# A gated graph network on one core: the final adds, the first loads and the first layer norms in another order

## The chip, the cores and the metric

The kernel runs on one core of one Trainium2 chip. The metric is the device time of one execution in microseconds; for several runs the median is given.

## The reference

```python
# x: (32, 512, 256) f32, adj: (32, 512, 512) int32, weight: (3, 256, 256), w_ih, w_hh: (768, 256)
def layernorm(x, eps=1e-5):
    return (x - mean(x)) / sqrt(var(x) + eps)

def gru_cell(inp, h):
    i_r, i_z, i_n = split(inp @ w_ih.T + b_ih, 3)
    h_r, h_z, h_n = split(h @ w_hh.T + b_hh, 3)
    r, z = sigmoid(i_r + h_r), sigmoid(i_z + h_z)
    n = tanh(i_n + r * h_n)
    return (1 - z) * n + z * h

A = (adj != 0)
h = maximum(layernorm(x), 0)
for i in range(3):
    m = einsum('bnd,de->bne', h, weight[i])
    h = gru_cell(einsum('bst,bsd->btd', A, m), h)
return x + h
```

## The kernel before

The 32 graphs go through the core in 16 pairs. A pair is six items: item q is layer q // 2 of graph q % 2. Pair 0 and pair 15 are written out, pairs 1 to 14 are a hardware loop on each engine. Every engine runs its own fixed list of instructions, and semaphores tie the lists together, so an instruction that waits holds back all that stands behind it on its engine.

Every matrix is held as the sum of two float16 parts (`_hi`, `_lo`), and a product is three matmuls (hi hi, hi lo, lo hi). The two halves of the nodes (t0, t1) are not multiplied separately: a scheme of seven products on sums of halves is used. Its sums over the state are `t_sb[0..3]` on VectorE (`t1_sum`, `t32_sum`, `t4_sum`, L701 to L717), its weight sums the forms (`make_forms`, L831, and the difference `s3` at L913). ScalarE makes the `_hi` parts and copies `a_ps` and `p_ps` out, GpSimd (POOL) makes the `_lo` parts.

One item on TensorE (from L964): aggregation `agg_ps` from `nat_hi`, `nat_lo` and `mask` (L981, L983); `m1` into `a_ps`; `hn_ps[0]`; `m5` into `p_ps`; `hn_ps[1]`; `in_ps[0]`; `u2` onto `b_ps`; `r1` onto `a_ps`; then, after a wait for `u4_ready`, `r2` onto `p_ps`; `u3` onto `b_ps`; `in_ps[1]`; and after a wait for `z2_ready`, `z1` onto `b_ps`. `r2` and `z1` need two sums by VectorE: the shared sum `p_ps = b_ps + m5_sb` (L788, releases `u4_ready`) and `z2_sb = b_ps + m5_sb` (L801, releases `z2_ready`).

One item on VectorE (from L758): `t32_sum`, `low_agg`, the new state of the item before (`renew`, L755), `t4_sum`; then extra work, depending on the item; the shared sum (L788); more extra work; `z2` (L801); the gates (`gate_n`, `pre_n`), `t1_sum` of the next item and `weigh`. The extra work ahead of the shared sum is `add_out` of the pair before at items 1 and 2 (two adds at L685 that make the output), `ln_statistics` of the next pair's graph m at items 2 and 3 (`ahead`), `make_mask` at items 4 and 5, and in pair 0 `make_forms` at items 1 and 3.

In pair 0 the second graph's layer norm runs inside item 0: `first_ln(1)` ahead of the shared sum, `ln_offset(0, 1)` behind it, `ln_center` and `ln_hi` on ScalarE behind the first `r_gate`, `ln_lo` on POOL behind `t_low(3)`.

SP issues all transfers in one queue. At the start: the weights of layer 0, w_ih in two parts, the other weights, w_hh, x of graph 0, the biases, adj of graph 0, x and adj of graph 1. In a pair: `turn_h0` (transposes of the two parts of the first state, after waiting for both), `turn_fin` (transposes of the last state), the loads of `adj`, the two stores of the pair before, and `turn_h` (transposes of the new state) of every item. Before the loop the weights are multiplied together (12 products, L1067), and a scale is found from the largest absolute weights (L858 to L897).

Of the kernel before, what the change touches and what calls it, by code (L numbers as in the profile page):

```python
# [43 lines left out]
def gnn_kernel(nc, x, adj, w_t, wih_t, whh_t, bih, bhh, out):  # L44
# [16 lines left out]
    with ctx:  # L61
# [237 lines left out]
        def _(sp):  # L299
# [15 lines left out]
            def turn_h0(p, m, first=False):  # L315

                sp.wait_ge(ln_hi_ready, graphs(p, m))
                sp.wait_ge(ln_lo_ready, graphs(p, m))
                if not first:
                    sp.wait_ge(z1_ready, items(p - 1, ITEMS - 2 + m))  # L320
                for nat, tr in ((nat_hi[m], hT_hi[m][0]), (nat_lo[m], hT_lo[m][0])):
                    sp.dma_start_transpose(tr[:, :, :].rearrange("p d (c i) -> p (d c) i", i=P),
                                           nat[:, :, :, :].rearrange("p d c i -> p (d c i)")
                                           ).then_inc(turned[m], 16)
# [23 lines left out]
            def pair(p, first=False, last=False):  # L348
# [5 lines left out]
                if not last:  # L354
                    for m in range(2):
                        sp.wait_ge(mask_ready, graphs(p, m))
                        load_adj(p + 1, m)
                if not first:
                    store(p - 1, 0)
                turn_h(p, 0)  # L360
                if not first:
                    store(p - 1, 1)
                turn_h(p, 1)
# [12 lines left out]
            for g in range(2):  # L376
                cols = slice(g * WCOLS, (g + 1) * WCOLS)
                sp.dma_start(wih_sb[:, :, cols], wih_v[:, :, cols]).then_inc(wih_loaded[g], 16)
            for l in range(1, LAYERS):
                sp.dma_start(w_sb[:, l, :, :], w_v[:, l, :, :]).then_inc(w_loaded, 16)  # L380
            sp.dma_start(whh_sb[:, :, :], whh_t.rearrange("(c p) g -> p c g", p=P)).then_inc(whh_loaded, 16)
            load_x(0, 0)
# [3 lines left out]
            load_x(0, 1)  # L386
# [12 lines left out]
        def _(pool):  # L399
# [60 lines left out]
            def item(p, q, first, last):  # L460
                l, m = q // 2, q % 2
                t_low(p, q, 1)
                if first and q == 0:
                    rstd(0, 1)
                t_low(p, q, 2)
                if not (first and q == 0):
                    state_lo(*before(p, q))
                t_low(p, q, 3)
                if l == 1 and not last:
                    rstd(p + 1, m)  # L470
                if first and q == 0:
                    ln_lo(0, 1)
# [25 lines left out]
            t1_low(0, 0)  # L498
            form_low(0, 2)
# [10 lines left out]
        def _(act):  # L510
# [41 lines left out]
            def item(p, q, first, last):  # L552
# [12 lines left out]
                t_high(p, q, 2)  # L565
                act.wait_ge(m5_ready, items(p, q))
# [14 lines left out]
                if first and q == 0:  # L581
                    ln_center(0, 1)
                    ln_hi(0, 1)
# [69 lines left out]
        def _(dve):  # L653
# [104 lines left out]
            def item(p, q, first, last):  # L758
                l, m = q // 2, q % 2
                ahead = l == 1 and not last  # L760
# [23 lines left out]
                if ahead:  # L784
                    dve.wait_ge(ln_stats, SC * graphs(p + 1, m))
# [22 lines left out]
                if ahead:  # L808
                    ln_offset(p + 1, m)
# [20 lines left out]

            def make_forms(l):  # L831

                wx = prod_sb[:, l, :, :]
                if l > 0:
                    dve.wait_ge(form_lo_ready, 3 * l)
                    dve.wait_ge(s3_lo_ready, 1)
                dve.scalar_tensor_tensor(out=form_sb[:, 0, :, :], in0=wx[:, :, D:2 * D], scalar=wx_scale[:, 0:1],
                                         in1=whh_sb[:, :, D:2 * D], op0=ALU.mult, op1=ALU.add).then_inc(form_ready, 1)
                dve.wait_ge(form_ready, 3 * l + 1)
                dve.tensor_tensor(form_sb[:, 1, :, :], form_sb[:, 0, :, :], whh_sb[:, :, 0:D],  # L840
# [268 lines left out]
```

## Time and profile before

| what | value |
|---|---|
| median of 3 runs | 1880.1 us (1866.57 to 1891.6) |
| profiled execution | 1882.45 us |
| its span | 1880.5 us |
| TensorE busy | 1772.4 us (94%), 12007 matmuls |
| VectorE busy | 1440.8 us (77%) |
| ScalarE busy | 1166.4 us (62%) |
| POOL busy | 1068.8 us (57%) |
| mean granted TensorE clock | 0.976 |

The profile lists the instructions of one execution. An engine's idle time stands in brackets with what ended it; a stretch shows how long each engine was busy in it and the granted clock of TensorE as a share of full speed. Times are in us from the start of the span unless they are marked ns. PE is TensorE, PEld its weight load, DVE VectorE, ACT ScalarE, POOL GpSimd, SP the engine that issues transfers.

### The profile page before, as it was taken

What the parts mean: (1) busy time and instruction counts of PE and PEld (TensorE: products, weight loads), DVE (VectorE), ACT (ScalarE), POOL (GpSimd) and SP (SyncE); (2) the same over time, 40 slices, a digit from 0 to 9 for tenths busy, and PEclk for the clock granted to TensorE, in tenths of its full rate; (3) what the DMA queues carried; (4) which work ended last, traced back from release to release, by engine and by line L of the source; (5) the groups of instructions that cost most, each with busy time, mean ns of one, the idle gap of its engine ahead of it and who ended that gap; (6) DMA issues with size and microseconds to landing.
All of it is one profiled execution on the core that took longest, in us unless ns stands there. A gap on an engine that the chain in (4) does not pass through costs nothing.

```text
span 1880.5 us, 32350 instructions
## 1 busy us (share of the span) xinstructions
PE 1772.4 (94%) x12007; PEld 1190.5 (63%) x12007; DVE 1440.8 (77%) x1919; ACT 1166.4 (62%) x2012; POOL 1068.8 (57%) x626
## 2 busy tenths in 40 slices
PE   8799999999899999999999999998999999999997
PEld 5566665666566666566666666665666665666665
DVE  6787878778587787878777778786787878777776
ACT  5676665765557666575665757655576565766655
POOL 3657465664556656566474655645556474665643
PEclk9999999999899999999999999998999999999999
DMA  4433333332333324232333242423424242332231
GB/s 140 99 71 92 78 67 101 73 95 67 67 103 73 95 72 107 56 88 80 93 86 88 60 109 67 100 67 57 112 68 101 67 95 72 78 89 67 46 79 45
DMA packets 337776, 153.57 MB, mean 82 GB/s; under 512 B 270656, under 2 KB 321088, under 8 KB 337728
## 3 DMA queue, kind: packets, MB, share of 16 engines
q1 hardware_dynamic: 337728, 152.88, 32.9%
q8 instruction: 36, 0.59, 0.1%
q14 instruction: 12, 0.10, 0.0%
HBM read 69.47 MB, written 16.78 MB: 46 GB/s over the span
## 4 chain that ended last, share of the span: by engine, by line
PE 67%; DVE 18%; issue 9%; ACT 5%; POOL 1%; DVEq 0%; DMA 0%; SPq 0%; POOLq 0%
PE agg_ps L981 6%; PE agg_ps L983 6%; DVE x_out L685 6%; PE b_ps L956 5%; PE b_ps L960 5%; PE b_ps L958 5%; PE p_ps L956 4%; PE p_ps L960 4%; PE p_ps L958 4%; PE hn_ps L940 3%; PE hn_ps L939 3%; PE hn_ps L941 3%; PE a_ps L956 3%; PE a_ps L958 3%; PE a_ps L960 3%
## 5 line engine op out<-in xcount | busy, mean ns | idle before, releaser
L439 POOL TENSOR_TENSOR t_lo<-t_sb,t_hi 128x512 f16<-128x512 f32 x288 | 437.1, 1532 | 315.7 <-ACT t_hi L538 315.7
L433 POOL TENSOR_TENSOR t_lo<-t_sb,t_hi 128x512 f16<-128x512 f32 x96 | 155.7, 1622 | 404.0 <-ACT t_hi L533 404.0
L981 PE MATMUL agg_ps<-mask,nat_hi 128*128 128x512 f16 x768 | 294.9, 384 | 13.1 <-issue 10.7
L983 PE MATMUL agg_ps<-mask,nat_lo 128*128 128x512 f16 x768 | 295.0, 384 | 0.0
L801 DVE TENSOR_TENSOR stage<-b_ps,stage 128x512 f32<-128x512 f32 x96 | 66.4, 691 | 296.3 <-PE b_ps L960 296.3
L427 POOL TENSOR_TENSOR hT_lo<-hT,hT_hi 128x1024 f16<-128x1024 f32 x95 | 232.8, 2450 | 15.2 <-ACT hT_hi L528 6.0
L538 ACT ACTIVATE t_hi<-t_sb 128x512 f16<-128x512 f32 x288 | 169.3, 619 | 81.7 <-DVE t_sb L711 81.5
L590 ACT ACTIVATE n_sb<-n_sb,bih_sb,gate_unscale 128x512 f32<-128x512 f32 x192 | 145.8, 806 | 79.5 <-DVE n_sb L736 79.5
L747 DVE TENSOR_TENSOR r_sb<-z_sb,r_sb 128x1024 f32<-128x1024 f32 x96 | 170.6, 1777 | 29.2 <-ACT z_sb L549 28.9
L956 PE MATMUL p_ps<-agg_hi,form_hi 128*128 128x256 f16 x384 | 111.7, 291 | 72.7 <-DVE p_ps L788 72.7
L755 DVE SCALAR_TENSOR_TENSOR hT<-n_sb,r_sb 128x1024 f32<-128x1024 f32 x96 | 178.4, 1858 | 0.0
L528 ACT ACTIVATE hT_hi<-hT 128x1024 f16<-128x1024 f32 x95 | 100.4, 1057 | 120.0 <-DVE hT L755 120.0
L543 ACT ACTIVATE r_sb<-p_ps,bsum,gate_unscale 128x256 f32<-128x256 f32 x192 | 97.8, 560 | 108.7 <-PE p_ps L960 108.7
L549 ACT ACTIVATE z_sb<-stage,bsum,gate_unscale 128x256 f32<-128x256 f32 x192 | 104.9, 593 | 95.3 <-DVE stage L801 95.3
L543 ACT ACTIVATE r_sb<-a_ps,bsum,gate_unscale 128x256 f32<-128x256 f32 x192 | 97.4, 557 | 99.7 <-PE a_ps L960 99.5
L939 PE MATMUL hn_ps<-hT_hi,wh_hi 128*128 128x512 f16 x384 | 145.8, 380 | 0.0
L940 PE MATMUL hn_ps<-hT_lo,wh_hi 128*128 128x512 f16 x384 | 145.8, 380 | 0.0
L941 PE MATMUL hn_ps<-hT_hi,wh_lo 128*128 128x512 f16 x384 | 145.7, 379 | 0.0
L729 DVE SCALAR_TENSOR_TENSOR n_sb<-hn_ps,bhn,r_sb 128x512 f32<-128x512 f32 x192 | 134.4, 742 | 2.7 <-ACT r_sb L543 2.7
L981 PEld LDWEIGHTS agg_ps<-mask,nat_hi 128*128 128x128 f16 x768 | 75.8, 99 | 94.7 <-issue 15.1
L742 DVE SCALAR_TENSOR_TENSOR r_sb<-n_sb,hT 128x1024 f32<-128x1024 f32 x96 | 117.7, 1226 | 23.6 <-ACT n_sb L590 20.1
L983 PEld LDWEIGHTS agg_ps<-mask,nat_lo 128*128 128x128 f16 x768 | 75.8, 99 | 85.9 <-issue 7.6
(150 smaller groups left out, 5229.7 us busy)
## 6 DMA issues: line engine op xcount, KB each, us to landing
adj_in<-adj SPq DMA_DIRECT2D x32, 1024.0 KB, 7.5
x_in<-x SPq DMA_DIRECT2D x32, 512.0 KB, 4.0
x_out<-x SPq DMA_DIRECT2D x32, 512.0 KB, 4.2
out<-x_out SPq DMA_DIRECT2D x32, 512.0 KB, 3.3
nat_hi<-hT_hi SPq DMA_TRANSPOSE x64, 3.1
nat_lo<-hT_lo SPq DMA_TRANSPOSE x64, 3.2
stage<-w_t SPq DMA_DIRECT2D x3, 256.0 KB, 4.8
stage<-wih_t SPq DMA_DIRECT2D x2, 384.0 KB, 4.4
```

Source lines behind the costliest of these rows:

```text
L427: pool.tensor_tensor(hT_lo[m][(l + 1) % 2][:, :, :], hT[m][:, :, :], hT_hi[m][(l + 1) % 2][:, :, :], ALU.subtract).then_inc(h_lo_ready, 1)
L439: pool.tensor_tensor(t_lo[:, k, :, :], t_sb[:, k, :, :], t_hi[:, k, :, :], ALU.subtract).then_inc(t_lo_ready, 1)
L543: act.activation(r_sb[:, j, t * HN:(t + 1) * HN], src[:, j, :], ACT.Sigmoid, bias=bsum[:, j:j + 1], scale=gate_unscale[:, 0:1]).then_inc(d ...
L755: dve.scalar_tensor_tensor(out=hT[m][:, :, :], in0=n_sb[:, :, :], scalar=H_SCALE, in1=dif_sb[:, :, :], op0=ALU.mult, op1=ALU.subtract).the ...
L939: pe.matmul(dst, w_hi[:, d, :], x_hi[:, d, :], start=d == 0, stop=False)
L940: pe.matmul(dst, w_hi[:, d, :], x_lo[:, d, :], start=False, stop=False)
L941: last = pe.matmul(dst, w_lo[:, d, :], x_hi[:, d, :], start=False, stop=d == DC - 1)
L956: pe.matmul(dst[:, c, :], w_hi[:, d, cols], x_hi[:, d, :], start=start and c == 0 and d == 0, stop=False, skip_group_check=True)
L958: pe.matmul(dst[:, c, :], w_hi[:, d, cols], x_lo[:, d, :], start=False, stop=False, skip_group_check=True)
L960: last = pe.matmul(dst[:, c, :], w_lo[:, d, cols], x_hi[:, d, :], start=False, stop=d == DC - 1, skip_group_check=True)
L981: pe.matmul(agg_ps[:, j, :], nat_hi[m][:, j, c, :], mask[m][:, c, :], start=c == 0, stop=False)
L983: mm = pe.matmul(agg_ps[:, j, :], nat_lo[m][:, j, c, :], mask[m][:, c, :], start=False, stop=c == SC - 1)
```

## The change

- VectorE: `add_out` at items 1 and 2 stands behind the shared sum and not ahead of it. The statistics of the next pair's first graph move from item 2 to item 0 (item 1 in pair 0); those of the second graph stay at item 3. POOL's `rstd` moves with them.
- SP: `turn_h(p, 0)` and `turn_h(p, 1)` go ahead of the stores of the pair before. `turn_h0` waits for each part by itself, ahead of that part's transpose. At the start x of graph 0 is loaded third, ahead of the later weights, and x of graph 1 ahead of the biases and of adj.
- Start of the first pair: VectorE takes the first graph's statistics between the weight maxima, the second graph's behind the scales; the three forms are made one by one between other work, and `s3` ahead of `t1_sum`. ScalarE centres the first graph after five copies of products rather than eight, and the second graph ahead of the copy of `m5`. POOL's `rstd` and `ln_lo` of the second graph come sooner. TensorE makes `hn_ps[1]` of the first item ahead of `m5`.

```diff
@@ SP: turn_h0
-                sp.wait_ge(ln_hi_ready, graphs(p, m))
-                sp.wait_ge(ln_lo_ready, graphs(p, m))
                 if not first:
                     sp.wait_ge(z1_ready, items(p - 1, ITEMS - 2 + m))
-                for nat, tr in ((nat_hi[m], hT_hi[m][0]), (nat_lo[m], hT_lo[m][0])):
+                for done, nat, tr in ((ln_hi_ready, nat_hi[m], hT_hi[m][0]), (ln_lo_ready, nat_lo[m], hT_lo[m][0])):
+                    sp.wait_ge(done, graphs(p, m))
                     sp.dma_start_transpose(...)
@@ SP: pair
+                turn_h(p, 0)
                 if not first:
                     store(p - 1, 0)
-                turn_h(p, 0)
+                turn_h(p, 1)
                 if not first:
                     store(p - 1, 1)
-                turn_h(p, 1)
@@ SP: first loads
+            load_x(0, 0)
             for l in range(1, LAYERS):
                 sp.dma_start(w_sb[:, l, :, :], w_v[:, l, :, :]).then_inc(w_loaded, 16)
             sp.dma_start(whh_sb[:, :, :], whh_t.rearrange("(c p) g -> p c g", p=P)).then_inc(whh_loaded, 16)
-            load_x(0, 0)
+            load_x(0, 1)
             sp.dma_start(bih_sb[:, :], bih).then_inc(b_loaded, 16)
             sp.dma_start(bhh_sb[:, :], bhh).then_inc(b_loaded, 16)
             load_adj(0, 0)
-            load_x(0, 1)
             load_adj(0, 1)
@@ POOL: item
                 t_low(p, q, 1)
+                t_low(p, q, 2)
                 if first and q == 0:
-                    rstd(0, 1)
-                t_low(p, q, 2)
-                if not (first and q == 0):
+                    ln_lo(0, 1)
+                else:
                     state_lo(*before(p, q))
                 t_low(p, q, 3)
-                if l == 1 and not last:
-                    rstd(p + 1, m)
-                if first and q == 0:
-                    ln_lo(0, 1)
+                if q in (1 if first else 0, 3) and not last:
+                    rstd(p + 1, q // 2)
@@ POOL: start
             t1_low(0, 0)
+            rstd(0, 1)
             form_low(0, 2)
@@ ACT: item
                 t_high(p, q, 2)
+                if first and q == 0:
+                    ln_center(0, 1)
+                    ln_hi(0, 1)
                 act.wait_ge(m5_ready, items(p, q))
                 act.activation(m5_sb, p_ps[:, :, :], ACT.Copy).then_inc(m5_copied, 1)
...
                 r_gate(a_ps, 0, r1_sig)
-                if first and q == 0:
-                    ln_center(0, 1)
-                    ln_hi(0, 1)
@@ ACT: start
-            for n in range(8):
+            for n in range(5):
                 copy_product(n)
             ln_center(0, 0)
             ln_hi(0, 0)
+            for n in range(5, 8):
+                copy_product(n)
             act.wait_ge(scales_ready, 4)
...
-            copy_product(8)
             act.wait_ge(wh_scaled, 1)
             act.activation(wh_hi[:, :, :], whh_sb[:, :, :], ACT.Copy).then_inc(wh_hi_ready, 1)
-            for n in range(9, WPRODS):
+            split_form(0, 0)
+            for n in range(8, WPRODS):
                 copy_product(n)
-            split_form(0, 0)
+            split_form(0, 1)
             split_layer(0)
+            split_form(0, 2)
             t1_high(0, 0)
-            split_form(0, 1)
-            split_form(0, 2)
@@ DVE: item
-                ahead = l == 1 and not last
+                ahead = q in (1 if first else 0, 3) and not last
+                g = q // 2
...
                 t4_sum(p, q)
                 if start:
-                    first_ln(1)
-                if q in (1, 2) and not first:
-                    add_out(p - 1, q - 1)
+                    ln_offset(0, 1)
                 if ahead:
-                    dve.wait_ge(x_loaded[m], loads(p + 1))
-                    ln_statistics(m)
+                    dve.wait_ge(x_loaded[g], loads(p + 1))
+                    ln_statistics(g)
...
                 dve.tensor_tensor(p_ps[:, :, :], b_ps[:, :, :], m5_sb, ALU.add).then_inc(u4_ready, 1)
                 if ahead:
-                    ln_mean_var(m)
-                    dve.wait_ge(ln_aggr, SC * graphs(p + 1, m))
-                    ln_eps(m)
+                    ln_mean_var(g)
+                    dve.wait_ge(ln_aggr, SC * graphs(p + 1, g))
+                    ln_eps(g)
+                if q in (1, 2) and not first:
+                    add_out(p - 1, q - 1)
                 if start:
-                    ln_offset(0, 1)
                     dve.wait_ge(adj_loaded[1], 16)
                     make_mask(1)
@@ DVE: start (first_ln becomes first_statistics and first_mean, make_forms a loop of make_form)
+            first_statistics(0)
+            first_mean(0)
             dve.wait_ge(w0_loaded, 16)
             dve.wait_ge(w_loaded, 16 * (LAYERS - 1))
             dve.tensor_reduce(wmax[:, 0:1], w_sb ...)
+            ln_offset(0, 0)
             dve.wait_ge(whh_loaded, 16)
             dve.tensor_reduce(wmax[:, 2:3], whh_sb ...)
-            first_ln(0)
...
-            ln_offset(0, 0)
...
+            first_statistics(1)
+            dve.wait_ge(prod_copied, PER_LAYER)
+            dve.wait_ge(wh_scaled, 1)
+            make_form(0, 0)
+            dve.wait_ge(prod_ready, 2 * PER_LAYER)
+            make_form(0, 1)
             dve.wait_ge(adj_loaded[0], 16)
             make_mask(0)
             dve.wait_ge(wh_hi_ready, 1)
             dve.tensor_tensor(wh_lo[:, :, :], whh_sb[:, :, :], wh_hi[:, :, :], ALU.subtract).then_inc(wh_lo_ready, 1)
             dve.wait_ge(prod_ready, WPRODS)
-            dve.wait_ge(prod_copied, PER_LAYER)
-            make_forms(0)
+            make_form(0, 2)
+            first_mean(1)
+            dve.tensor_tensor(form_sb[:, 3, :, :], ...).then_inc(s3_ready, 1)
             t1_sum(0, 0)
             split_layer_lo(0)
-            dve.tensor_tensor(form_sb[:, 3, :, :], ...).then_inc(s3_ready, 1)
@@ PE: item
+                if start:
+                    candidate(hn_ps[1] ...).then_inc(hn_ready, 1)      # ahead of m5 into p_ps
...
```

## Rows read from the trace of the kernel before

**Rows 1.** Waits of TensorE: engine line <- releaser: us in total, times, longest
```profile
PE p_ps L956 <- DVE p_ps L788: 72.7, 32, 3.8
PE agg_ps L981 <- issue: 10.7, 4, 3.9
PE p_ps L956 <- POOL t_lo L433: 6.9, 2, 4.7
PE agg_ps L981 <- POOL nat_lo L451: 2.5, 2, 1.7
PE a_ps L956 <- DMA hT_lo<-nat_lo: 1.9, 1, 1.9
PE b_ps L948 <- DMA hT_lo<-nat_lo: 1.6, 1, 1.6
```

**Rows 2.** Stretches: length, busy us of each engine, granted clock, DMA share, GB/s
```profile
911.70:965.10 53.40, 53.40 (x373) 36.38 (x372) 42.07 (x59) 38.51 (x67) 33.11 (x20) 1.00 0.35 79
1002.30:1025.00 22.70, 19.66 (x126) 12.93 (x125) 17.93 (x30) 11.00 (x19) 9.89 (x7) 0.92 0.27 69
488.04:514.76 26.72, 21.69 (x126) 12.91 (x125) 12.43 (x17) 11.79 (x20) 13.90 (x8) 0.81 0.28 47
1012.20:1101.00 88.80, 87.40 (x605) 58.98 (x603) 70.58 (x92) 59.89 (x104) 53.82 (x31) 1.00 0.33 82
```

**Rows 3.** VectorE in order of time, pair 8: start, us, instruction, [idle before <-releaser]
```profile
949.46 0.70 DVE L788 TENSOR_TENSOR p_ps<-b_ps,stage 128x512 f32<-128x512 f32 x1
...
967.26 0.70 DVE L788 TENSOR_TENSOR p_ps<-b_ps,stage 128x512 f32<-128x512 f32 x1 [1.45 <-PE b_ps L960]
971.19 0.69 DVE L801 TENSOR_TENSOR stage<-b_ps,stage 128x512 f32<-128x512 f32 x1 [3.23 <-PE b_ps L960]
...
983.53 3.57 DVE L685 SCALAR_TENSOR_TENSOR x_out<-ln_y,x_out 128x512 f32<-128x512 f32 x2
987.03 0.68 DVE L788 TENSOR_TENSOR p_ps<-b_ps,stage 128x512 f32<-128x512 f32 x1
...
1006.45 1.39 DVE L656 BATCH_NORM_STATS2 ln_st<-x_in 128x6 f32<-128x256 f32 x4
1008.03 0.70 DVE L788 TENSOR_TENSOR p_ps<-b_ps,stage 128x512 f32<-128x512 f32 x1 [0.19 <-DVE ln_st L656]
...
1013.24 0.69 DVE L801 TENSOR_TENSOR stage<-b_ps,stage 128x512 f32<-128x512 f32 x1 [4.03 <-PE b_ps L960]
```

**Rows 4.** Line L685 over the whole span: duration ns min/median/max, first and last start
```profile
L685 DVE SCALAR_TENSOR_TENSOR x_out<-ln_y,x_out x62: 680/1047/2615, 181.4 to 1869.9; 128x512 f32<-128x512 f32 x62
```

**Rows 5.** POOL in order of time, items 0 and 1 of pair 8
```profile
968.46 1.16 POOL L439 TENSOR_TENSOR t_lo<-t_sb,t_hi 128x512 f16<-128x512 f32 x1
...
971.65 2.13 POOL L421 TENSOR_TENSOR hT<-hT_hi,hT_lo 128x1024 f32<-128x1024 f16 x1
...
984.25 2.30 POOL L427 TENSOR_TENSOR hT_lo<-hT,hT_hi 128x1024 f16<-128x1024 f32 x1 [0.23 <-ACT hT_hi L528]
```

**Rows 6.** TensorE in order of time, first matmul of z1 in item 2
```profile
1014.34 0.27 PE L956 MATMUL b_ps<-t_hi,wx_hi 128*128 128x256 f16 x1
```

**Rows 7.** VectorE: shared sum of pair 1, item 0, and of pair 15, item 5
```profile
165.15 0.70 DVE L788 TENSOR_TENSOR p_ps<-b_ps,stage 128x512 f32<-128x512 f32 x1 [1.45 <-PE b_ps L960]
...
1862.25 0.70 DVE L788 TENSOR_TENSOR p_ps<-b_ps,stage 128x512 f32<-128x512 f32 x1 [1.45 <-PE b_ps L960]
```

**Rows 8.** Pair 0: DMA rate in 40 slices to 30 us; ScalarE; shared sums
```profile
GB/s 0 0 96 262 263 318 354 345 348 355 381 399 345 363 351 399 388 380 365 358 381 382 374 139 5 0 0 0 0 0 0 22 161 18 181 233 145 206 345 109
...
19.48 1.06 ACT L521 ACTIVATE nat_hi<-ln_y 128x1024 f16<-128x1024 f32 x1
...
42.88 0.70 DVE L788 TENSOR_TENSOR p_ps<-b_ps,stage 128x512 f32<-128x512 f32 x1 [0.73 <-PE b_ps L960]
...
71.27 0.69 DVE L788 TENSOR_TENSOR p_ps<-b_ps,stage 128x512 f32<-128x512 f32 x1
```

**Rows 9.** Waits of SP's queue: line <- releaser: us in total, times, longest
```profile
SPq L320 <- PE b_ps L960: 87.7, 30, 3.2
```

More of the change, by code:

```diff
@@ L784, in item @@
                 if ahead:
-                    dve.wait_ge(ln_stats, SC * graphs(p + 1, m))
+                    dve.wait_ge(ln_stats, SC * graphs(p + 1, g))
                 dve.wait_ge(u2_ready, items(p, q))
@@ L808, in item @@
                 if ahead:
-                    ln_offset(p + 1, m)
+                    ln_offset(p + 1, g)
                 if (q < ITEMS - 1 or not last) and not start:
@@ L829, in split_layer_lo @@
                                          op1=ALU.subtract).then_inc(wx_lo_ready, 1)
-            def make_forms(l):
[L833 to L840, printed above, removed]
-                                  ALU.subtract).then_inc(form_ready, 1)
-                dve.wait_ge(form_ready, 3 * l + 2)
-                dve.scalar_tensor_tensor(out=form_sb[:, 2, :, :], in0=wx[:, :, 0:D], scalar=wx_scale[:, 0:1],
-                                         in1=form_sb[:, 1, :, :], op0=ALU.mult, op1=ALU.subtract).then_inc(form_ready, 1)
@@ L846, in first_ln, with make_form @@
-            def first_ln(m):
-                dve.wait_ge(x_loaded[m], 16)
-                ln_statistics(m)
+            def make_form(l, k):
+                wx = prod_sb[:, l, :, :]
+                if k > 0:
+                    dve.wait_ge(form_ready, 3 * l + k)
+                if k == 0:
+                    dve.scalar_tensor_tensor(out=form_sb[:, 0, :, :], in0=wx[:, :, D:2 * D], scalar=wx_scale[:, 0:1],
+                                             in1=whh_sb[:, :, D:2 * D], op0=ALU.mult,
+                                             op1=ALU.add).then_inc(form_ready, 1)
+                elif k == 1:
+                    dve.tensor_tensor(form_sb[:, 1, :, :], form_sb[:, 0, :, :], whh_sb[:, :, 0:D],
+                                      ALU.subtract).then_inc(form_ready, 1)
+                else:
+                    dve.scalar_tensor_tensor(out=form_sb[:, 2, :, :], in0=wx[:, :, 0:D], scalar=wx_scale[:, 0:1],
+                                             in1=form_sb[:, 1, :, :], op0=ALU.mult,
+                                             op1=ALU.subtract).then_inc(form_ready, 1)
@@ L850, in first_ln, with first_mean @@
+            def make_forms(l):
+                dve.wait_ge(form_lo_ready, 3 * l)
+                dve.wait_ge(s3_lo_ready, 1)
+                for k in range(FORMS - 1):
+                    make_form(l, k)
+            def first_mean(m):
                 dve.wait_ge(ln_stats, SC * (m + 1))
@@ L853, in first_ln, with first_statistics @@
                 ln_eps(m)
+            def first_statistics(m):
+                dve.wait_ge(x_loaded[m], 16)
+                ln_statistics(m)
             for g in range(2):
@@ L908, in _ @@
             dve.wait_ge(prod_ready, WPRODS)
-            dve.wait_ge(prod_copied, PER_LAYER)
-            make_forms(0)
+            make_form(0, 2)
+            first_mean(1)
+            dve.tensor_tensor(form_sb[:, 3, :, :], whh_sb[:, :, 0:D], whh_sb[:, :, D:2 * D],
+                              ALU.subtract).then_inc(s3_ready, 1)
             t1_sum(0, 0)
             split_layer_lo(0)
-            dve.tensor_tensor(form_sb[:, 3, :, :], whh_sb[:, :, 0:D], whh_sb[:, :, D:2 * D],
-                              ALU.subtract).then_inc(s3_ready, 1)
             dve.wait_ge(biases_ready, 2)
@@ L1001, in item @@
                           hl[:, :, :]).then_inc(hn_ready, 1)
-                if not start:
+                if start:
+                    candidate(hn_ps[1][:, :], wh_hi[:, :, 2 * D + P:3 * D], wh_lo[:, :, 2 * D + P:3 * D],
+                              hh[:, :, :], hl[:, :, :]).then_inc(hn_ready, 1)
+                else:
                     pe.wait_ge(r2_sig, halves(*before(p, q), DC - 1))
@@ L1010, in item @@
                     pe.wait_ge(gated, halves(*before(p, q), 1))
-                candidate(hn_ps[1][:, :], wh_hi[:, :, 2 * D + P:3 * D], wh_lo[:, :, 2 * D + P:3 * D], hh[:, :, :],
-                          hl[:, :, :]).then_inc(hn_ready, 1)
+                    candidate(hn_ps[1][:, :], wh_hi[:, :, 2 * D + P:3 * D], wh_lo[:, :, 2 * D + P:3 * D],
+                              hh[:, :, :], hl[:, :, :]).then_inc(hn_ready, 1)
                 pe.wait_ge(agg_hi_ready, halves(p, q, DC - 1))
```

## The prediction

> **What bounds the kernel now.** I read three things, in this order. The waits of TensorE come first [rows 1]: one of them, p_ps at L956 on the VectorE sum at L788, makes 72.7 us in 32 times. That is `r2`, the product which accumulates onto `p_ps` and can't start before `p_ps = b_ps + m5_sb` (the shared sum) is written. The stretches by engine come next [rows 2]: in 53.40 us in the middle of a pair TensorE is busy for 53.40 us at full granted clock, so outside these waits TensorE alone sets the pace; a stretch with the wait has it busy for 19.66 of 22.70 us at a granted clock of 0.92. Last is the order on VectorE around the wait [rows 3]. One item takes 967.26 - 949.46 = 17.80 us from shared sum to shared sum. At item 1 of a pair the two final adds (L685, 3.57 us) stand ahead of the sum, and the next sum comes 987.03 - 967.26 = 19.77 us after the last; at item 2 the two adds and four statistics instructions (1.39 us) stand ahead of it, and the distance is 21.00 us.
>
> **The final adds behind the sum.** What these waits cost over the kernel needs no guess about clocks: it is the excess over 17.80 us per item. The shared sum of pair 1, item 0 starts at 165.15 us, that of pair 15, item 5 at 1862.25 [rows 7]: 1697.10 us for 89 items, against 89 x 17.80 = 1584.2. Of the excess of 112.9 us, two items are something else: TensorE stands in agg_ps with no releaser shown ("issue" [rows 1]), and the first of the two takes 26.72 us at a granted clock of 0.81 [rows 2]; twice 26.72 - 17.80 is 17.8 us, which this change doesn't touch. The rest, 95.1 us over 15 pairs (6.3 each), comes from the 30 items with adds ahead of the sum: the waits, and the matmuls at 1.2 GHz behind the longer ones. If the sum no longer waits for the adds, all 95.1 us goes.
>
> Where do the adds go? Behind the sum, ahead of the second sum (`z2`, L801). There VectorE idles 3.23 us [rows 3]. One add alone takes 680 ns; its median is 1047 and its longest 2615 ns [rows 4]. The long ones lie over POOL's instructions: at item 1 POOL's hT_lo ends at 984.25 + 2.30 = 986.55 [rows 5] and the two adds at 983.53 + 3.57 = 987.10 [rows 3], so an add that meets a POOL instruction ends 0.55 us after it. At the new place (taken from item 0, where no add stands) POOL ends hT_lo at about 968.5, when its t_lo of 1.16 us starts [rows 5]. The first add then ends at 968.5 + 0.55 = 969.05; t_lo waits for that and ends near 970.1; the second add ends near 970.6, ahead of 971.19. So I take the adds as hidden, by 0.6 us. From both sides: without any meeting they take 1.36 us; at the longest row each, 5.2 us, the second sum would be 967.9 + 5.2 - 971.2 = 1.9 us late. TensorE needs that sum at `z1`, 1014.34 - (1013.24 + 0.69) = 0.41 us after it is done [rows 3, 6], so the worst case costs 1.5 us in each of 30 items, 45 us.
>
> The Trainium skill, "SBUF — State Buffer", section "Who interferes with whom", says that a VectorE instruction with two SBUF inputs and a GpSimd one that reads SBUF lock each other out for a whole instruction, and that whoever is first holds the lock. The durations above agree (2615 against 680 ns). By the rule alone, without the turn-taking that the rows show, each add could lose a whole POOL instruction, and that would be the worst case just priced.
>
> **The statistics.** Those of graph 0 of the next pair move from item 2 to item 0, ahead of the sum there, where VectorE idles 1.45 us [rows 7]; four take 1.39, so they fit by 0.06. If they missed by as much as 0.5 us, the slack of the sum before `r2` would take most of it; I price this at nothing (0 to 0.3 us a pair, 0 to 4 in all). On POOL, `rstd` (about 1 us) now stands ahead of `fin_sum` and of `sum_h0` at item 0, so the state sum that ended at 971.65 + 2.13 = 973.8 [rows 5] ends near 974.8. The `t1` sum, which starts about 974.3, then starts some 0.6 us late, and queued behind it on VectorE are `weigh` and the next item's `t` sums. They had 1.45 us before the next shared sum (the idle time of item 0, which item 1 has too once the adds are gone). So nothing; beyond 1.45 us late each us costs one per pair, 15 in all.
>
> **Turns and stores.** SP waits last for z1 in `turn_h0` of the loop (87.7 us in 30 times [rows 9]), so separate waits for the two parts bring nothing there. The turns of the new state pass the stores in SP's queue: they go out earlier, and the stores have a whole item. Zero.
>
> **The start.** Outside the shared sum TensorE waits in pair 0 for t_lo 6.9 us, nat_lo 2.5, turned parts 1.6 and 1.9 [rows 1]: 12.9 us. The loads go through SP's queue in order, at some 360 GB/s [rows 8]: x (0.5 MB) goes ahead of 1.28 MB of weights, so it comes some 3.5 us sooner and the weights about 1.5 us later. VectorE gives `ln_nb` before the last weight maximum, and ScalarE centres after five product copies, so nat_hi, which starts at 19.48 [rows 8], starts near 15, and its turn, the state sum and t1 follow some 4 to 5 us earlier. The scale chain is delayed by 0.5 us (weights later) and the last products with it, so the first aggregation starts about when it did (22.7). The second graph's statistics come forward into VectorE's idle time at the start, so its nat_lo and turned parts are there when TensorE asks. Of the 12.9 us I leave these: 0.9 us for agg_lo and t_lo of item 0; 1.2 for `m5_copied`, which now queues on ScalarE behind the centring and nat_hi of graph 1; 0.8 for t1 of graph 1 (all three my estimates, from laying the durations end to end). And item 1 of pair 0 gets 1.3 us of statistics ahead of its late sum (behind three forms, 71.27 in [rows 8]). 12.9 - 2.9 - 1.3 = 8.7 us. Bounds: 4 (half the waits stay) and 13 (none does).
>
> **Sum.** 95.1 + 8.7 = 103.8 us. The profiled execution has a span of 1880.5 and a time of 1882.45, so 1.95 us lie around it: 1880.5 - 103.8 + 1.95 = 1778.65, about 1779 us. The median of the runs shown, 1880.1, is 2.4 us lower than the profiled run, and the runs differ by up to 25.
>
> **Rivals.**
> - The adds still cost something. In their new place they meet POOL's hT_lo, t_lo and ln_y one after the other and take up to 5.2 us; `z2` is late, and TensorE waits ahead of `z1` instead of `r2`. For it speaks the longest add of 2615 ns; against it, that in the old place an add got in between two POOL instructions and POOL was the one to wait. It gives at most 45 us back: 1779 + 45 = 1824. Chance 0.09.
> - The two items with "issue" waits vanish or come oftener: -18 or +9 us, 1761 or 1788. Within the forecast's range.
> - The state sum of item 0 is late by more than its slack because POOL now holds `rstd`, and rstd waits on VectorE. At 2 us over the slack, 30 us: 1809. Against it, `ln_eps` is done about 1.3 us behind the sum, while POOL is still in t_lo. Chance 0.04.
> - Slower: the clock. Unbroken work could bring the granted clock down for long. TensorE at 1.2 GHz for T us loses T/2, so 208 us at 1.2 GHz eat the whole gain and 283 us make it slower by 2%: 1918. For it speaks only that the longest unbroken stretch here is about 90 us; against it, that the clock was 1.00 through it (1012.20 to 1101.00 in [rows 2]), and that the low stretches follow waits. Chance 0.03. The Trainium skill, "TensorE: Matmul & The Clock Gate", section "Part 1: The HAM clock gate", lets the clock fall after idling and adds that one or two busy cores never trip the current limit; no run here shows the latter.
>
> **How the numbers follow.** Forecast 0.84, adds 0.09, state sum 0.04, clock 0.03. The forecast's own range: the start's bounds (-4 to +5), the "issue" items (-18 to +9), the median against the profiled run (-2): 1758 to 1797. From 1758 to 1800 it holds 8 in 10. The forecast (0.84), the adds (0.09) and half of the state sum's chance (0.02) lie below 1842 and are faster by over 2%: 0.95. The other half, a state sum over 4 us late beyond its slack, would lie within 2%, about what a measurement of this kernel can tell from no change: 0.02. Slower: 0.03.
>
> **What would show it.** In the new profile the wait p_ps L956 on the shared sum should be gone but for two in pair 0; the distance from sum to sum should be 17.80 us at all six items; the adds should take 2.5 to 2.9 us a pair and end before the second sum, whose idle time should shrink to about 0.6 us; granted clock 1.00 in the loop outside the "issue" items; first shared sum near 37 us, second near 61 to 63. It is wrong if TensorE waits for z2 at L801, if p_ps still waits in items 0 to 2, or if the clock falls without a wait before it.

## The result, and the profile after

| | before | changed |
|---|---|---|
| median | 1880.1 us (4 runs) | 1774.4 us (4 runs, 1764.2 to 1775.5) |
| profiled execution, span | 1880.5 us | 1772.3 us |
| TensorE busy | 94% | 98% |
| mean granted clock | 0.976 | 0.992 |

The ratio is 0.943, with an interval of 0.936 to 0.950; taken again on another chip, 0.943 (0.940 to 0.946). The change is faster by 5.7%. The prediction was 1779 us with a range of 1758 to 1800. Here and below a ratio leaves out executions over 1.5% above the fastest of the same kernel, while a median counts every execution.

The waits of TensorE in the changed kernel (engine line <- releaser: us in total, times, longest); the first two answer to the first two of [rows 1], and line numbers have shifted between the two kernels, so that the shared sum is L788 before and L786 here:

```profile
PE p_ps L974 <- DVE p_ps L786: 9.4, 3, 4.3
PE agg_ps L999 <- issue: 6.1, 3, 3.8
PE p_ps L974 <- POOL t_lo L432: 3.2, 2, 2.4
```

The 72.7 us on the shared sum have become 9.4, all in pair 0. VectorE around the sum, items 0 to 2 of pair 8, to be laid beside [rows 3] (start, us, instruction, idle before it):

```profile
906.18 1.39 DVE L655 BATCH_NORM_STATS2 ln_st<-x_in 128x6 f32<-128x256 f32 x4
907.78 0.70 DVE L786 TENSOR_TENSOR p_ps<-b_ps,stage 128x512 f32<-128x512 f32 x1 [0.21 <-PE b_ps L978]
...
925.51 0.70 DVE L786 TENSOR_TENSOR p_ps<-b_ps,stage 128x512 f32<-128x512 f32 x1 [1.27 <-PE b_ps L978]
926.12 3.01 DVE L684 SCALAR_TENSOR_TENSOR x_out<-ln_y,x_out 128x512 f32<-128x512 f32 x2
929.44 0.69 DVE L800 TENSOR_TENSOR stage<-b_ps,stage 128x512 f32<-128x512 f32 x1 [0.32 <-PE b_ps L978]
...
943.31 0.70 DVE L786 TENSOR_TENSOR p_ps<-b_ps,stage 128x512 f32<-128x512 f32 x1 [1.45 <-PE b_ps L978]
943.92 2.75 DVE L684 SCALAR_TENSOR_TENSOR x_out<-ln_y,x_out 128x512 f32<-128x512 f32 x2
947.24 0.69 DVE L800 TENSOR_TENSOR stage<-b_ps,stage 128x512 f32<-128x512 f32 x1 [0.57 <-PE b_ps L978]
```

The sums stand 925.51 - 907.78 = 17.73 and 17.80 us apart; it was 19.77 and 21.00. Each sum is now started by TensorE's own product (`<-PE b_ps`), so VectorE is no longer late. The two adds lie between the two sums and leave 0.32 and 0.57 us of idle time ahead of the second.

Three stretches of the changed kernel (length, busy us of each engine, granted clock, DMA share, GB/s):

```profile
160.03:1754.06 1594.03, 1588.23 (x11038) 1080.54 (x11036) 1284.87 (x1728) 1055.68 (x1831) 972.36 (x561) 1.00 0.34 85
1014.60:1100.00 85.40, 85.40 (x598) 58.37 (x597) 69.86 (x97) 57.67 (x102) 49.55 (x30) 1.00 0.38 98
1100.00:1130.94 30.94, 25.14 (x149) 15.11 (x147) 17.30 (x23) 14.05 (x23) 17.20 (x10) 0.83 0.25 40
```

The first runs from the shared sum of pair 1, item 0 to that of pair 15, item 5: 1594.03 us for 89 items. 89 x 17.80 = 1584.2; the rest, 9.8 us, is nearly all one "issue" item, in which TensorE stands at the aggregation with no releaser shown. That item lies in the third stretch. In the second TensorE is busy for all of 85.40 us.

The account of the 108.2 us between the two spans: 1697.10 - 1594.03 = 103.1 us lie between those two sums. Two "issue" items before and one after are 17.8 (as the prediction took them, 26.72 twice) against 9.8 us of it; so 95 us are the adds' and 8 us are chance, since the number of such items varies between executions of one kernel (last section). The start (165.15 against 160.03) is 5.1 us. The end is the same. The profile of the kernel with the start alone (below), whose loop is that of before without an "issue" item, confirms the 95: it takes 1680.5 us for the same 89 items, 96 more than 1584.5.

### The profile page after: what moved, and what is told of

It reads as the page before. It is cut to its first block, busy times and chain, and to the rows that moved or that the text cites. A ratio compares the mean times of both kernels' runs of the same rounds, so it can differ in the third digit from the quotient of the medians.

```text
span 1772.3 us, 32350 instructions
## 1 busy us (share of the span) xinstructions
PE 1741.6 (98%) x12007; PEld 1182.3 (67%) x12007; DVE 1418.9 (80%) x1919; ACT 1164.0 (66%) x2012; POOL 1068.9 (60%) x626
## 4 chain that ended last, share of the span: by engine, by line
PE 95%; DVE 3%; issue 1%; ACT 1%; POOL 0%; DVEq 0%; POOLq 0%; ACTq 0%
PE agg_ps L999 9%; PE agg_ps L1001 9%; PE b_ps L974 7%; PE b_ps L976 7%; PE b_ps L978 7%; PE p_ps L974 5%; PE p_ps L978 5%; PE p_ps L976 5%; PE a_ps L974 5%; PE a_ps L976 5%; PE a_ps L978 5%; PE hn_ps L959 5%; PE hn_ps L958 5%; PE hn_ps L957 5%; PE in_ps L959 2%; PE in_ps L958 2%
## 5 line engine op out<-in xcount | busy, mean ns | idle before, releaser
L426 POOL TENSOR_TENSOR hT_lo<-hT,hT_hi 128x1024 f16<-128x1024 f32 x95 | 226.0, 2379 | 15.3 <-ACT hT_hi L526 6.6
L721 DVE SCALAR_TENSOR_TENSOR agg_lo<-agg_ps,agg_hi 128x512 f16<-128x512 f32 x192 | 123.0, 682 | 0.0
L974 PE MATMUL p_ps<-agg_hi,form_hi 128*128 128x256 f16 x384 | 105.8, 276 | 9.4 <-DVE p_ps L786 9.4
```

Of the source, the lines that this page charges most:

```text
L426: pool.tensor_tensor(hT_lo[m][(l + 1) % 2][:, :, :], hT[m][:, :, :], hT_hi[m][(l + 1) % 2][:, :, :], ALU.subtract).then_inc(h_lo_ready, 1)
L974: pe.matmul(dst[:, c, :], w_hi[:, d, cols], x_hi[:, d, :], start=start and c == 0 and d == 0, stop=False, skip_group_check=True)
```

## Experiments: which edit makes the gain in the loop

Four kernels, on one chip beside the kernel before (median 1877.3 us there).

**The adds alone.** The kernel before with

```diff
-                if q in (1, 2) and not first:          # ahead of the shared sum
-                    add_out(p - 1, q - 1)
...
+                if q in (1, 2) and not first:          # behind it, after ln_eps
+                    add_out(p - 1, q - 1)
```

> The kernel before with one edit: the final adds behind the shared sum; stores still ahead of the turns in SP's queue. In the trace of before the turned lo part of item 0's state lands at 992.86 us and the aggregation of item 2 starts at 993.00, with the store released by the adds in front of the turn. Theory (the order of stores and turns carries part of the change): with the sum on time the aggregation could start at about 991.4, while store and turn now go out some 1.1 us later, so TensorE waits about 2.6 us for the turned part at items 2 and 3 of each of 15 pairs, 78 us: 1880 - 95 + 78 = about 1863 us. Rival (what the prediction said: the order of stores and turns is worth nothing): 1785 us, no wait at the aggregation.

Measured: 1878.0 us, a ratio of 0.999 (0.995 to 1.004). The adds' edit by itself gains nothing. TensorE's waits say where the gain went:

```profile
PE agg_ps L981 <- DMA nat_lo<-hT_lo: 81.1, 30, 3.9
PE p_ps L956 <- DVE p_ps L786: 7.3, 2, 3.8
```

The wait at the shared sum is gone but for pair 0, and 81.1 us in 30 times have taken its place: the aggregation of items 2 and 3 waits for the turned lo part of the state. SP's queue in that kernel, pair 8, item 1, whose shared sum starts at 994.70 us and whose adds end at 998.14:

```profile
994.70 0.70 DVE L786 TENSOR_TENSOR p_ps<-b_ps,stage 128x512 f32<-128x512 f32 x1 [1.45 <-PE b_ps L960]
995.31 2.83 DVE L685 SCALAR_TENSOR_TENSOR x_out<-ln_y,x_out 128x512 f32<-128x512 f32 x2
...
998.17 0.38 SPq L313 DMA_DIRECT2D out<-x_out  x1
998.60 1.75 SPq L332 DMA_TRANSPOSE nat_hi<-hT_hi  x1
1000.39 1.48 SPq L332 DMA_TRANSPOSE nat_lo<-hT_lo  x1
```

The store waits for the adds, and both turns stand behind the store although the state was ready. In the changed kernel the same three go out in the other order, beside a sum at 925.51 us:

```profile
924.83 1.24 SPq L331 DMA_TRANSPOSE nat_hi<-hT_hi  x1
927.04 1.23 SPq L331 DMA_TRANSPOSE nat_lo<-hT_lo  x1
929.15 0.39 SPq L313 DMA_DIRECT2D out<-x_out  x1
```

The lo part's turn is issued 1000.39 - 994.70 = 5.7 us after the sum in the one and 1.5 us after it in the other. The aggregation comes 6.3 us after the sum when nothing holds it, and a turn takes 3.2 us to land, so the first is 5.7 + 3.2 - 6.3 = 2.6 us late; 81.1 / 30 is 2.7. The waits were forecast rightly (78 us); the median is 15 us above the 1863 because the forecast had no term for the clock behind these waits (next lines).

**The adds and the turns.** The same with

```diff
+                turn_h(p, 0)
                 if not first:
                     store(p - 1, 0)
-                turn_h(p, 0)
+                turn_h(p, 1)
                 if not first:
                     store(p - 1, 1)
-                turn_h(p, 1)
```

> The kernel before with two edits: the final adds behind the shared sum, and the turns of items 0 and 1 ahead of the stores. Theory: these two are the whole gain of the loop, as the statistics that stay ahead of item 2's sum (1.39 us) fit into 1.45 us of idle time there: about 1785 us, items 17.80 us apart. Rival (the statistics had to move): item 2 stays 0.6 to 1.4 us late, 1794 to 1806 us.

Measured: 1775.1 us, ratio 0.949 (0.944 to 0.955); in its profile the 14 pairs of the loop take 106.82 us each, as in the changed kernel, and TensorE waits for nothing in them. From the shared sum of pair 1, item 0 to that of pair 15, item 5 the adds alone (first line) and the adds with the turns (second line) show:

```profile
167.89:1863.87 1695.98, 1609.56 (x11038) 1082.15 (x11037) 1276.54 (x1732) 1064.26 (x1831) 974.64 (x561) 0.99 0.33 80
167.83:1752.33 1584.50, 1584.50 (x11038) 1079.86 (x11037) 1275.54 (x1732) 1055.86 (x1831) 981.78 (x561) 1.00 0.35 86
```

In the second TensorE is busy for all of 1584.50 us at full clock. In the first the same 11038 matmuls take 25 us longer at a granted clock of 0.99, and TensorE waits for 86 us (81.1 for the turns, the rest in one "issue" item). Item 2 with the statistics still in it:

```profile
949.65 1.39 DVE L656 BATCH_NORM_STATS2 ln_st<-x_in 128x6 f32<-128x256 f32 x4
951.24 0.70 DVE L786 TENSOR_TENSOR p_ps<-b_ps,stage 128x512 f32<-128x512 f32 x1 [0.19 <-PE b_ps L960]
952.37 2.24 DVE L685 SCALAR_TENSOR_TENSOR x_out<-ln_y,x_out 128x512 f32<-128x512 f32 x2
955.11 0.69 DVE L801 TENSOR_TENSOR stage<-b_ps,stage 128x512 f32<-128x512 f32 x1 [0.50 <-PE b_ps L960]
```

The statistics fit ahead of the sum with 0.19 us to spare and the adds behind it with 0.50. So these two edits are the whole gain of the loop. The adds are worth nothing without the turns; the next two kernels show that the turns are worth nothing without the adds. The separate waits of `turn_h0`, which this kernel lacks, are worth nothing either: its pairs take the same 106.82 us.

**The statistics alone.** The kernel before with the first graph's statistics at item 0 in the loop:

```diff
-                ahead = l == 1 and not last
+                ahead = q in (2 if first else 0, 3) and not last
+                g = 1 if q == 3 else 0
```

> The kernel before with the statistics of the next pair's first graph at item 0 instead of item 2 (pair 0 as it was); the adds stay ahead of the sum. Theory: items 1 and 2 are both late by the adds alone, as pair 15 of before is, where no statistics stand (19.78 and 19.41 us apart, then 17.45: 3.2 us a pair); against 6.4 a pair in the loop that is 3.1 x 14 = 43 us: about 1837 us. Rival (the adds alone cost as much as adds and statistics, since the low clock comes with any wait): no gain, 1880 us.

Measured: 1829.2 us, ratio 0.978 (0.972 to 0.983). That is 48 us between the medians and 42 by the ratio, where 43 were forecast. Most pairs of the loop before take about 113.3 us and these take 110.2, which is 3.1 x 14 = 43. 110.2 is still 3.4 above the 106.8 of six items, and TensorE still waits for the sum:

```profile
PE p_ps L957 <- DVE p_ps L789: 51.8, 32, 3.5
```

So the statistics' move is worth 42 to 48 us while the adds stand ahead of the sum, and nothing once they stand behind it. The two gains don't add up: both take the same wait.

**The adds put back.** The changed kernel with `add_out` ahead of the shared sum.

> The changed kernel with one edit undone: the final adds ahead of the shared sum again. Theory: 15 pairs x 3.2 us = 49 us more, about 1823 us, p_ps waiting on the shared sum in 30 more items. Rival (the adds are only part, start and statistics carry the gain): at most 20 us more, 1794 us.

Measured: 1816.1 us, ratio 0.972 (0.966 to 0.977); its pairs take 110.24 us against 106.82, 15 x 3.4 = 51 us, and TensorE waits 55.1 us for the sum in 33 times. The forecast of 49 us holds: the median is 42 us above the changed kernel's 1774.4, and 51 above its 1765.0 of the last experiment, where most executions seem free of "issue" items. In the loop this kernel and the last one (statistics moved, turns behind the stores) differ in SP's order and waits alone, and their pairs take the same 110.2 us: the turns' move alone is worth nothing while the adds stand ahead. This closes the loop: adds ahead and statistics in item 2 cost 6.3 us a pair, adds ahead alone 3.4, statistics alone 0.

## Experiments: how much room there is behind the sum

The changed kernel with further VectorE instructions behind the adds, on constant data and with an unused result (the output is untouched):

```diff
                     add_out(p - 1, q - 1)
+                    for k in range(n):
+                        dve.bn_stats(extra[:, k, :], whh_sb[:, 0, 0:256])
```

Two more (n = 2):

> The changed kernel with two more VectorE instructions (statistics on constant data, result unused, 0.35 us each, no second SBUF input) behind the final adds at items 1 and 2 of every later pair. Theory (room behind the sum is the idle time before the second sum plus 0.41 us): 0.7 us against 0.32 + 0.41 at item 1 and 0.57 + 0.41 at item 2: no change, 1774 us, items still 17.8 us apart. Rival (the second sum has no slack before z1): 0.35 and 0.1 us a pair, 7 us more.

Measured: 1766.5 us, ratio 0.945 (0.943 to 0.948). The profile is of the longest of its five executions, 1791.9 us, with three "issue" items; the 11 pairs of the loop without one still take 106.8 us. Eight more (n = 8):

> The same with eight more instructions (2.7 us) at each of the two items. Theory: the second sum is late and TensorE waits at z1: 2.7 - 0.73 = 1.9 us at item 1 and 2.7 - 0.98 = 1.7 at item 2, 3.6 x 15 = 54 us more, about 1828 us; the wait is b_ps on the second sum, not p_ps. Rival (the prediction's slack is too small and VectorE's later idle time takes it): under 20 us more.

Measured: 1823.4 us, ratio 0.977 (0.974 to 0.979), 57 us above the kernel with two more on the same chip. The wait is where it was expected:

```profile
PE b_ps L977 <- DVE stage L803: 51.6, 30, 1.8
```

1.72 us each, against 1.9 and 1.7 forecast; the pairs take 110.67 us, 3.85 more, against 3.6. So the room behind the sum is the idle time ahead of the second sum and about 0.4 us more, and past it, as far as these 2.7 us reach, every us on VectorE is about one on TensorE. The changed kernel stands 0.7 us from that point at item 1.

## Experiments: the start

**The start alone.** The changed kernel with the loop as before (adds ahead of the sum, stores ahead of turns, statistics at items 2 and 3).

> The changed kernel with the loop as before: final adds ahead of the shared sum, stores ahead of the turns, statistics of the next pair's first graph at item 2 (item 1 in pair 0). Only the start and pair 0 are changed. Theory: the start is worth what the profiles show to pair 1's first shared sum, 165.2 against 160.0, 5 to 8 us: 0.3 to 0.4% faster than before, and items 1 and 2 cost their 6.4 us a pair. Rival (the start is worth nothing by itself): 1.00 of before.

Measured: 1861.1 us against 1870.7, ratio 0.996 (0.994 to 0.999): 0.36%, 6.7 us (the medians are 9.6 apart). Its pairs take 112.9 to 114.5 us, as those of before do. Pair 1 begins at 160.46 us, and the stretch to the shared sum of pair 15, item 5 holds no "issue" item:

```profile
160.46 0.70 DVE L788 TENSOR_TENSOR p_ps<-b_ps,stage 128x512 f32<-128x512 f32 x1 [1.45 <-PE b_ps L978]
160.46:1840.97 1680.51, 1615.05 (x11038) 1089.04 (x11037) 1307.39 (x1732) 1057.01 (x1831) 974.93 (x561) 0.98 0.33 81
```

Against the 1584.50 us of the adds with the turns that is 96.0 us: 65.5 us of waits for the sum and 30.6 us of slower matmuls. So these waits cost half as much again as they last.

Over all profiles pair 1 begins at 165.2 to 167.9 us with the start as before (four kernels) and at 160.0 to 162.2 with the changed one (six kernels), 5.7 us between the means. The edits of the start (loads, and the orders on VectorE, ScalarE, POOL and TensorE) were not taken apart; which of them carries this stays open.

**The copy of m5 first.** The changed kernel's pair 0 has its first two shared sums at 41.39 and 64.60 us (42.88 and 71.27 before, [rows 8]). Ahead of the first ScalarE does this:

```profile
37.63 2.08 ACT L513 ACTIVATE ln_y<-x_in,ln_nb,ln_rs 128x256 f32<-128x256 f32 x4 [2.27 <-DVE ln_nb L671]
39.74 1.06 ACT L519 ACTIVATE nat_hi<-ln_y 128x1024 f16<-128x1024 f32 x1
40.70 0.58 ACT L568 ACTIVATE stage<-p_ps 128x512 f32<-128x512 f32 x1
```

The last is the copy of m5 which the sum needs. The edit:

```diff
-                if first and q == 0:
-                    ln_center(0, 1)
-                    ln_hi(0, 1)
                 act.wait_ge(m5_ready, items(p, q))
                 act.activation(m5_sb, p_ps[:, :, :], ACT.Copy).then_inc(m5_copied, 1)
+                if first and q == 0:
+                    ln_center(0, 1)
+                    ln_hi(0, 1)
```

> The changed kernel with ScalarE's copy of m5 ahead of the second graph's centring in item 0 of pair 0. Theory (the first shared sum, at 41.39 us and not the predicted 37, waits for that copy): first shared sum at about 39.6 us, everything behind it 1.7 us earlier, pair 1 at 158.3 instead of 160.0; in the median under 2 us. Rival (TensorE is late by itself there): first sum unmoved or the gain is lost at the second graph's aggregation.

Measured: 1765.1 us, ratio 0.948 (0.942 to 0.953). The first sum moved as the theory said and nothing came of it, as the rival said:

```profile
39.77 0.70 DVE L786 TENSOR_TENSOR p_ps<-b_ps,stage 128x512 f32<-128x512 f32 x1 [1.59 <-PE b_ps L978]
...
160.74 0.70 DVE L786 TENSOR_TENSOR p_ps<-b_ps,stage 128x512 f32<-128x512 f32 x1 [0.21 <-PE b_ps L978]
```

The second sum is at 64.35 us in this kernel and at 64.60 in the changed one. VectorE's statistics and forms ahead of it, which run without a gap from 59.02 us on in the changed kernel, set it, not the first sum.

**VectorE's work of pair 0 behind the sum.** The previous kernel with, in pair 0 (abridged),

```diff
-                if ahead: ln_statistics(g)                       # ahead of the shared sum, items 1 and 3
-                if first and q % 2 == 1: make_forms(l + 1)       # the same
...
+                if ahead and first: ln_statistics(g)             # behind it
+                if first and q in (0, 2): make_forms(q // 2 + 1)
...
-                if first and q in (1, 2): split_layer_lo(q)      # behind it already
+                if first and q in (1, 3): split_layer_lo((q + 1) // 2)
```

> The previous kernel with, in pair 0, the statistics of the next pair behind the shared sum of items 1 and 3, the forms of layer 1 and 2 behind the shared sum of items 0 and 2, and the lo part of the weights behind that of items 1 and 3. Theory (what is left of the waits in pair 0 is VectorE's work ahead of the shared sum at items 1 and 3, 4.5 and 3.7 us with low clock behind): items 17.8 to 18.9 us apart in pair 0, pair 1 at about 148 us instead of 160, 12 us less: about 1762 us. Rival (the work is only late at the second sum instead): gain under 4 us.

Measured: 1757.1 us, ratio 0.941 (0.938 to 0.943), and pair 1 begins at

```profile
154.04 0.70 DVE L783 TENSOR_TENSOR p_ps<-b_ps,stage 128x512 f32<-128x512 f32 x1 [0.21 <-DVE ln_st L655]
```

that is 6 us sooner than in the changed kernel, half of the 12 forecast. What remains in pair 0 is in its waits:

```profile
PE b_ps L977 <- DVE stage L803: 2.7, 2, 2.2
PE p_ps L977 <- POOL t_lo L432: 2.4, 1, 2.4
PE p_ps L977 <- DVE p_ps L783: 0.4, 1, 0.4
```

The forms behind the sum of item 0 now delay the second sum, so part of the wait went from `r2` to `z1`, as the rival had it for all.

To see whether the difference stands, both kernels once more on one chip:

> The changed kernel, unedited, beside the next one on the same chip. Expected 1764 to 1775 us, by whether an item with TensorE waiting at the aggregation for nothing shown falls into it.

> The kernel with pair 0's statistics, forms and lo parts behind the shared sum and the copy of m5 first, once more. Theory: 6 to 7 us faster than the changed kernel, as pair 1 starts at 154.0 and not 160.0: 1757 us. Rival (the earlier difference was that of the odd items): as the changed kernel.

Measured: 1765.0 us for the changed kernel (ratio 0.943, 0.940 to 0.946) and 1757.7 for the other (0.941, 0.938 to 0.945). The intervals against the kernel before overlap; the medians are 7.3 us apart, and so are the fastest runs (1764.4 and 1757.0). Pair 1 begins at 160.8 and 152.6 us in the two profiles. That is 0.4% on top of the change, less than one "issue" item (last section) can move a single execution.

## Why the prediction was right, point by point

The profiled execution came out 4.5 us below the forecast, and two errors of opposite sign are in that: one "issue" item fewer than the prediction kept took 8 us off, and the start gave 3.6 us less than the 8.7. That they nearly cancel is luck. The large term is not: it was forecast from the sums of one trace and measured twice (103.1 - 8 = 95 us in the changed kernel, 96 us against the loop of the start alone). The ends of the stated range, 1758 and 1797, don't follow from the bounds named for them, which add up to 1755 and 1793; the result lies inside either.

**The adds behind the sum, 95.1 us.** Right in size and in kind. The items are 17.80 us apart; the excess of 1594.03 us over 89 items is 9.8 us, and nearly all of it is the one "issue" item. The two experiments that leave only the adds ahead of the late sums cost 3.4 us a pair.

**Where the adds go, hidden by 0.6 us.** Right: 3.01 and 2.75 us where 2.7 was worked out, with 0.32 and 0.57 us left, no wait at `z1`. The way in which it was worked out holds to 0.01 us: each add ends 0.55 us after the POOL instruction that it met. At item 1 of pair 8 the adds of 1.44 and 1.64 us end at 927.56 and 929.13, and the two POOL instructions end at 927.01 and 928.57:

```profile
924.88 2.13 POOL L426 TENSOR_TENSOR hT_lo<-hT,hT_hi 128x1024 f16<-128x1024 f32 x1 [0.23 <-ACT hT_hi L526]
926.97 1.60 POOL L438 TENSOR_TENSOR t_lo<-t_sb,t_hi 128x512 f16<-128x512 f32 x1
```

The figure for item 1 was 0.3 us short because hT_lo ends 1.50 us after the start of the sum there and 1.24 us after it at item 0, from which the prediction took its rows. The slack of 0.41 us at `z1` was measured with eight more instructions, and the forecast from it held to within 0.2 us an item. The rival of the adds that still cost something is out for this kernel, but it is close: 0.7 us more at item 1 would begin to cost.

The Trainium skill, "SBUF — State Buffer", section "Who interferes with whom", states the exclusive lock between an add and a POOL instruction. The trace agrees with the lock (an add takes 0.68 us alone and up to 1.64 in the new place). It doesn't bear out the reading that every POOL instruction in turn could go first: VectorE and POOL took turns, and two adds that met three POOL instructions took 3.0 us, not 5.2. POOL's third, ln_y, was the one to wait and took 2.57 us instead of 2.12.

**The statistics, nothing.** Right, for more than the reason given. At item 0 they fit with 0.21 us to spare (907.78 above). They would have fitted at item 2 too, so once the adds are behind the sum the move is not needed.

**Turns and stores, "zero".** This step failed, though the total did not show it. The edit was costed as one that brings nothing, and what it covers was not named: with the adds later, the store in SP's queue is later, and the turns behind it too. Without the edit the whole gain of the loop is lost (1878 us), 81 us as waits of TensorE at the aggregation and the rest as slower matmuls behind them. The prediction did say that the turns "go out earlier"; it should have asked what happens to them if they don't, as it moved the end of the adds, which the store ahead of the turns waits for, from the start of the sum (987.10 against 987.03 in [rows 3]) to 3.4 us behind it. That the edit stood in the change all the same is what saved the total.

**The start, 8.7 us.** The right mechanism, sized too high: 5.1 us between the two profiles, 6.7 us with the start alone. The waits fell in kind as said (nat_lo and the turned parts gone, t_lo from 6.9 to 3.2, where 1.7 had been left; a wait of 1.5 for the first sum came in, where 1.2 had been left). From the second shared sum to pair 1 the kernels before and changed show:

```profile
71.27:165.15 93.88, 89.60 (x610) 60.39 (x611) 77.68 (x106) 64.39 (x110) 58.24 (x35) 0.98 0.26 58
64.60:160.03 95.43, 91.14 (x611) 61.17 (x612) 76.52 (x105) 64.38 (x110) 58.38 (x35) 0.96 0.25 56
```

So the second sum came 6.7 us sooner, and 1.5 us of that went again behind it, where the granted clock was lower (0.96 against 0.98) and the matmuls took 1.5 us longer. The prediction had no term for the clock there. The first sum came at 41.4 us and not near 37. The durations that were laid end to end were those of undisturbed instructions, but the start is where VectorE and POOL now work side by side. POOL's state sum and, on VectorE, the lo part of w_hh and the third form in the changed kernel:

```profile
24.09 3.63 POOL L420 TENSOR_TENSOR hT<-hT_hi,hT_lo 128x1024 f32<-128x1024 f16 x1
```

```profile
23.03 2.71 DVE L925 TENSOR_TENSOR wh_lo<-whh_sb,wh_hi 128x1536 f16<-128x1536 f32 x1
25.66 2.61 DVE L843 SCALAR_TENSOR_TENSOR stage<-prod_sb,wx_scale,stage 128x512 f32<-128x512 f32 x1
```

The state sum takes 2.13 us in the loop [rows 5] and 3.63 here; the third form takes 0.75 us at 63.93, alone, and 2.61 here. These stand ahead of t1, of the layer norm of the second graph and of the copy of m5, so the first sum is late by them; how much each of them does was not measured. That the second sum would be bound by VectorE's forms and statistics was right (64.60 us; 61 to 63 forecast), and it decides: the first sum's delay costs nothing past it.

**The other rivals.** The clock stayed at full speed: the stretch of 85.40 us with TensorE busy throughout has 1.00, the whole loop rounds to 1.00, and with the adds and the turns TensorE works through 1584.50 us without a gap at 1.00. The state sum of item 0 made nothing late: item 1's sum is on time.

**The "issue" items.** The prediction kept two of them; there was one. That moved the profiled time by 8 us, within what the range allowed for them.

## What to carry to other kernels

When an instruction is moved later, follow what it releases as carefully as what it held up: here a store waited for the adds, and the turns of the state stood behind that store in one queue, so that moving the adds alone changed a wait for the sum into a wait for a transfer that cost as much. Two pieces of work ahead of one late instruction don't each have a worth of their own; which of them is worth moving depends on whether the other has gone. The room behind a wait can be read off the trace as idle time plus the slack of the next user, and adding instructions until it costs is a cheap way to measure it.

## What the runs showed of the hardware

TensorE stops now and then at the first matmuls of a pair in the loop with nothing in the profile that it waits for, and its clock is low behind that, for 7 to 10 us in all. The 13 profiles hold eight such stops, each in the aggregation of a pair's item 0, where the hardware loop starts over, and none at another item. How often it comes varies from execution to execution of one kernel: the changed kernel had it once between pairs 9 and 10 in one profile and once between pairs 2 and 3 in another (a stretch of 27.00 us with TensorE busy for 21.02 at a granted clock of 0.87), and eight profiles of other kernels had none. It goes with one row of the page, the DMA queue of instructions (packets, MB, share):

```profile
q8 instruction: 27, 0.44, 0.1%
```

This is the changed kernel, with one such item. The kernel before has 36 packets and two such items, the one with two more instructions 45 and three, and the eight profiles without one all have 18; the adds alone have 27 and one. So nine more packets of instructions go with every such item. That TensorE waits for instructions to be fetched is the likely reading; the place fits it, but no run here changed it on purpose, and why it happens in some executions and not in others stays open.

The kernel before has two waits for the shared sum in every pair of its loop, at item 1 and at item 2; in pair 8:

```profile
987.77 0.28 PE L956 MATMUL p_ps<-agg_hi,form_hi 128*128 128x256 f16 x1 [1.44 <-DVE p_ps L788]
1008.79 0.40 PE L956 MATMUL p_ps<-agg_hi,form_hi 128*128 128x256 f16 x1 [3.04 <-DVE p_ps L788]
```

The waits of 1.4 us left TensorE's clock at full speed; those of 3.0 us were followed by matmuls at 1.2 GHz in 12 of the 14 pairs of the loop. With 4.5 us of waits in each, the two pairs whose clock stayed up took 4.8 us more than 106.82, and the ten others without an "issue" item 6.1 to 7.7.
